# Fused two-layer block on one Trainium2 core: attention over two query chunks at a time, with the softmax division and the splitting of the context done in the attention stage

**Profiler page.** The page is one execution under the profiler, slowest core; times in us unless marked ns, Lnnn a source line. Parts: engine busy times, 40 slices in busy tenths (PEclk is TensorE's granted clock), DMA queues, the critical chain, the costliest instruction groups (busy, mean ns, idle before and its releaser), DMA issues. The chain is left out here.

```text
span 3938.0 us, 61391 instructions
## 1 busy us (share of the span) xinstructions
PE 3610.3 (92%) x17724; PEld 2260.9 (57%) x17724; DVE 2339.6 (59%) x4632; ACT 1501.8 (38%) x2626; POOL 1981.5 (50%) x977
## 2 busy tenths in 40 slices
PE   6799998699699999999999999999995769999998
PEld 3677776477444444444444444444432558888887
DVE  3354646344498888888888888888843832222222
ACT  2111111222016666666666666666673112111111
POOL 1344443343116666666666666666674723333333
PEclk7899999799869999999999999999997889999999
DMA  6432231445630222220222221122005920000000
GB/s 239 136 101 90 77 115 54 150 176 208 176 66 12 61 60 64 61 62 18 55 63 61 61 64 35 37 62 60 12 12 187 293 104 33 32 32 32 32 32 33
DMA packets 178954, 320.80 MB, mean 81 GB/s; under 512 B 53795, under 2 KB 70339, under 8 KB 168775
## 3 DMA queue, kind: packets, MB, share of 16 engines
q1 hardware_dynamic: 170437, 311.39, 27.4%
q10 hardware_dynamic: 8256, 6.29, 0.7%
HBM read 219.44 MB, written 103.95 MB: 82 GB/s over the span
## 5 line engine op out<-in xcount | busy, mean ns | idle before, releaser
L1348 POOL TENSOR_TENSOR probs<-probs 128x1024 f32<-128x1024 f32 x512 | 1220.7, 2386 | 737.7 <-ACT probs L1251 737.4
L1251 ACT ACTIVATE probs<-ps 128x512 f32<-128x512 f32 x2048 | 1102.0, 601 | 676.8 <-PE ps L1162 449.6
L1289 DVE TENSOR_REDUCE mx<-ps 128x1 f32<-128x512 f32 x1344 | 872.0, 684 | 135.0 <-PE ps L1157 133.6
L1157 PE MATMUL ps<-k,q 126*128 126x512 f32 x2048 | 802.4, 427 | 40.9 <-DMA v<-v_d 32.4
L1162 PE MATMUL ps<-q,k 128*128 128x512 f32 x2048 | 801.3, 425 | 9.3 <-issue 6.4
L1162 PEld LDWEIGHTS ps<-q,k 128*128 128x128 f32 x2048 | 372.2, 189 | 519.2 <-DVE mx L1289 202.9
L1172 PE MATMUL ps<-probs,v 128*32 128x512 f32 x4096 | 546.9, 606 | 26.3 <-ACT cx L1233 24.2
L1284 DVE CUSTOM_DVE_ANT_0 trash<-ps,wide 128x512 f32<-128x512 f32 x704 | 472.1, 685 | 70.3 <-PE ps L1157 63.2
L1157 PEld LDWEIGHTS ps<-k,q 126*128 126x128 f32 x2048 | 398.4, 196 | 183.7 <-DVE mx L1284 39.7
L1856 POOL TENSOR_TENSOR u_lo<-u,u_hi 128x512 fp32r<-128x512 f32 x128 | 175.9, 1376 | 447.3 <-DVE u_hi L1806 447.3
L1310 DVE TENSOR_TENSOR ps<-ps,wt 128x256 f32<-128x256 f32 (+2 forms) x704 | 276.6, 438 | 177.6 <-PE ps L1162 177.5
(11 more groups left out here) (213 smaller groups left out, 4816.7 us busy)
## 6 DMA issues: line engine op xcount, KB each, us to landing
rb<-ratio_d SPq DMA_DIRECT2D x128, 128.0 KB, 5.3
q<-q_hi_d SPq DMA_DIRECT2D x32, 512.0 KB, 8.4
k<-k_hi_d SPq DMA_DIRECT2D x32, 512.0 KB, 11.0
ctx_t_d<-cx SPq DMA_DIRECT2D x128, 128.0 KB, 2.3
x<-x_d SPq DMA_DIRECT2D x16, 1024.0 KB, 5.7
xk<-in_x_t SPq DMA_DIRECT2D x8, 1024.0 KB, 11.9
xt<-in_x_chunks SPq DMA_DIRECT2D x8, 1024.0 KB, 7.6
y<-in_x_tiles SPq DMA_DIRECT2D x8, 1024.0 KB, 5.3
```

The source lines that it names most:

```text
L1157: pe.matmul(out, q[0:MROW, u, a, qt * P:(qt + 1) * P], k[0:MROW, u, a, kc * CH:(kc + 1) * CH], start=True, stop=True).then_inc(unit_mm, 1)
L1251: act.activation(pe_ring[:, t % RING, a, :], bank(n, u, at["score", t, a]), ACT.Exp).then_inc(exp_done, 1)
L1289: dve.tensor_reduce(out, scores, AX.X, ALU.max).then_inc(unit_max, 1)
L1348: pool.tensor_tensor(pp[:, d % ADDED, :, :], pe_ring[:, 2 * d % RING, :, :], pe_ring[:, (2 * d + 1) % RING, :, :], ALU.add).then_inc(added, 1)
```

**Timings so far.**

| what | value |
|---|---|
| time, median of 3 | 3941.0 us (3940.73 to 3942.49) |
| profiled execution, own time | 3939.8 us |
| its span | 3938.0 us |
| mean granted TensorE clock | 0.955 |
| PE busy over the span | 3610.3 us (92%) |
| DVE / ACT / POOL busy | 59% / 38% / 50% |
| attention's last DMA issue, 4 stores of sums | 2987.07 us |
| the projection's first load issued | 2992.48 us |

**Computes.**

```python
scores = einsum('bqhd,bkhd->bhqk', qh, kh) / sqrt(32)
scores = scores + transpose(rel_table[_rel_bucket(n)], (2, 0, 1))[None]
attn = softmax(scores, axis=-1)
ctxv = einsum('bhqk,bkhd->bqhd', attn, vh).reshape(B, n, 512)
x = x + g_msa[:, None, :] * (ctxv @ w_out + b_out)
```

**Modification.** The two query chunks 2h and 2h + 1 now alternate step by step over the 16 key tiles (a half, h = 0 or 1). The four row groups of the product bank hold (chunk 2h, head 0), (chunk 2h, head 1), (chunk 2h + 1, head 0), (chunk 2h + 1, head 1), each summed over all keys. The sums of a half go to DRAM, come back as 128 x 16 values, are inverted on VectorE, go out again and are broadcast over 32 partitions. GpSimd multiplies the context by them, ScalarE writes the upper part, GpSimd the lower part, and both parts are stored. SyncE issues these transfers of the previous half ahead of the loads of pair n + 2. The projection loads the two parts straight into the operands of its matmuls. The vector engine's program peels its first pair off the loop.

```diff
+        HALF = STEP // 2
+        QD, QQ = HALF // 2, HALF // 4
...
+        def tile(t):
+
+            return t // HALF * 2 + t % 2, t % HALF // 2
+
         def segment(t):
 
-            qc, kt = t // QB, t % QB
+            qc, kt = tile(t)
...
-        TAKE_AT = {(c + 1) * QB + 2: c for c in range(NQC - 1)}
+        INVERT_AT, SCALE_AT, UPPER_AT, LOWER_AT = 16, 24, 29, 30
...
-            def store(n, qc):
-                sp.wait_ge(av_taken, n * NQC + (qc + 1) + START)
-                for i in range(2):
-                    sp.dma_start(g["ctx_t"][i][bass.ds(n // PB, 1), bass.ds((n % PB) * (2 * HD), 2 * HD), qc * CH:(qc + 1) * CH]
-                                 .rearrange("o p s -> p (o s)"), cx[2 * HD * i:2 * HD * (i + 1), qc % 2, :]).then_inc(cx_out[qc % 2], 16)
-                sp.wait_ge(sum_taken, n * NQC + (qc + 1) + START)
+            def invert(n, h):
+                sp.wait_ge(sum_taken, n * 2 + h + 1 + START)
+                sp.dma_start(g["sums"][bass.ds(n * 2 + h, 1), :, :].rearrange("o i s -> (o i) s"), sx[0:P:HD, :]).then_inc(sx_out, 16)
+                sp.wait_ge(sx_out, n * 32 + (16 * h + 16) + START)
+                sp.dma_start(rc[:, :], g["sums"][bass.ds(n * 2 + h, 1), :, :].rearrange("o i (j x) -> (o i j) x", x=4 * CH // P)).then_inc(rc_in, 16)
+
+            def spread(n, h):
+                sp.wait_ge(rc_done, n * 2 + h + 1 + START)
+                sp.dma_start(g["inverse"][bass.ds(n * 2 + h, 1), :, :].rearrange("o i (j x) -> (o i j) x", x=4 * CH // P), rc[:, :]).then_inc(rc_out, 16)
+                sp.wait_ge(rc_out, n * 32 + (16 * h + 16) + START)
                 for i in range(4):
-                    sp.dma_start(g["sums"][i // 2][bass.ds(n * 2 + i % 2, 1), qc * CH:(qc + 1) * CH],
-                                 sx[HD * i:HD * i + 1, qc % 2, :]).then_inc(sx_out[qc % 2], 16)
+                    sp.dma_start(sx[HD * i:HD * i + HD, :], g["inverse"][bass.ds(n * 2 + h, 1), i, :].to_broadcast([HD, CH])).then_inc(ix_in, 16)
+
+            def store(n, h):
+                sp.wait_ge(cx_lo_done, n * 2 + h + 1 + START)
+                for part, src in ((g["ctx_hi"], cx_hi), (g["ctx_lo"], cx_lo)):
+                    for j in range(2):
+                        qc = 2 * h + j
+                        sp.dma_start(part[bass.ds(n // PB, 1), bass.ds((n % PB) * (2 * HD), 2 * HD), qc * CH:(qc + 1) * CH]
+                                     .rearrange("o p s -> p (o s)"), f32(src[2 * HD * j:2 * HD * (j + 1), :])).then_inc(cx_out, 16)
 
             def pair(n, u, ahead, last):
+                begun = not isinstance(n, int) or n > 0
+                if begun:
+                    store(n - 1, 0)
+                    invert(n - 1, 1)
+                    spread(n - 1, 1)
                 if ahead:
                     sp.wait_ge(av_mm, n * DUOS + A0 + START)
                     load(n + 2, (u + 2) % SETS)
-                for qc in range(NQC):
-                    if qc == NQC - 1 and not last:
-                        maxima(n + 1, (u + 1) % SETS)
-                    store(n, qc)
+                if begun:
+                    store(n - 1, 1)
+                invert(n, 0)
+                spread(n, 0)
+                if not last:
+                    maxima(n + 1, (u + 1) % SETS)
...
+            store(PAIRS - 1, 0)
+            invert(PAIRS - 1, 1)
+            spread(PAIRS - 1, 1)
+            store(PAIRS - 1, 1)
+            sp.wait_ge(cx_out, 128 * PAIRS + START)
...
             def product(n, u, d):
-                qc, kd = d // QD, d % QD
+                h, kd = d // QD, d % QD
                 if kd == 0:
-                    pe.wait_ge(av_taken, n * NQC + qc + START)
+                    pe.wait_ge(av_taken, n * 2 + h + START)
                 pe.wait_ge(exp_done, n * (2 * STEP) + (4 * d + 4 + E0) + START)
                 for i in range(4):
                     t, a = 2 * d + i // 2, i % 2
-                    mm = pe.matmul(av[HD * i:HD * i + HD, :], v[:, u, t % QB, HD * a:HD * a + HD],
+                    mm = pe.matmul(av[HD * i:HD * i + HD, :], v[:, u, kd, HD * a:HD * a + HD],
                                    pe_ring[:, t % RING, a, :], start=kd == 0, stop=kd == QD - 1)
                 mm.then_inc(av_mm, 1)
 
             def total(n, f):
-                qc, kf = f // QQ, f % QQ
+                h, kf = f // QQ, f % QQ
                 if kf == 0:
-                    pe.wait_ge(sum_taken, n * NQC + qc + START)
+                    pe.wait_ge(sum_taken, n * 2 + h + START)
                 pe.wait_ge(added, n * DUOS + (2 * f + 2 + A0) + START)
                 for i in range(4):
                     mm = pe.matmul(sums[HD * i:HD * i + HD, :], ones[:, :], pp[:, (2 * f + i // 2) % ADDED, i % 2, :],
...
-            def take_products(n, qc):
-                act.wait_ge(cx_out[qc % 2], n * (32 * (NQC // 2)) + 32 * (qc // 2) + START)
-                act.wait_ge(av_mm, n * DUOS + ((qc + 1) * QD + A0) + START)
-                act.activation(cx[:, qc % 2, :], av, ACT.Copy).then_inc(av_taken, 1)
-
-            def take_sums(n, qc):
-                act.wait_ge(sx_out[qc % 2], n * (64 * (NQC // 2)) + 64 * (qc // 2) + START)
-                act.wait_ge(sum_mm, n * QUADS + ((qc + 1) * QQ + Q0) + START)
-                act.activation(sx[:, qc % 2, :], sums, ACT.Copy).then_inc(sum_taken, 1)
+            def take_products(n, h):
+                if not isinstance(n, int) or n > 0:
+                    act.wait_ge(cx_lo_done, n * 2 + (h - 1) + START)
+                act.wait_ge(av_mm, n * DUOS + ((h + 1) * QD + A0) + START)
+                act.activation(cx[:, h, :], av, ACT.Copy).then_inc(av_taken, 1)
+
+            def take_sums(n, h):
+                act.wait_ge(scaled, n * 2 + h + START)
+                act.wait_ge(sum_mm, n * QUADS + ((h + 1) * QQ + Q0) + START)
+                act.activation(sx[:, :], sums, ACT.Copy).then_inc(sum_taken, 1)
+
+            def upper(n, h):
+                act.wait_ge(cx_out, n * 128 + 64 * h + START)
+                act.wait_ge(scaled, n * 2 + h + 1 + START)
+                act.activation(cx_hi[:, :], cx[:, h, :], ACT.Copy).then_inc(cx_hi_done, 1)
...
+                        if a == 0 and t % 4 < 2:
+                            act.wait_ge(added, n * DUOS + ((t - RING) // 4 * 2 + t % 4 + 1 + A0) + START)
                         if segment(t):
                             act.wait_ge(band_added, n * n_adds + (ADDS[t] + a + 1) + START)
...
+            def invert(n, h):
+                dve.wait_ge(rc_in, n * 32 + (16 * h + 16) + START)
+                dve.reciprocal(rc[:, :], rc[:, :]).then_inc(rc_done, 1)
...
+            def scale(n, h):
+                pool.wait_ge(av_taken, n * 2 + h + 1 + START)
+                pool.wait_ge(ix_in, n * 128 + (64 * h + 64) + START)
+                pool.tensor_tensor(cx[:, h, :], cx[:, h, :], sx[:, :], ALU.mult).then_inc(scaled, 1)
+
+            def lower(n, h):
+                pool.wait_ge(cx_out, n * 128 + 64 * h + START)
+                pool.wait_ge(cx_hi_done, n * 2 + h + 1 + START)
+                pool.tensor_tensor(cx_lo[:, :], cx[:, h, :], f32(cx_hi[:, :]), ALU.subtract).then_inc(cx_lo_done, 1)
+
             def pair(n):
+                begun = not isinstance(n, int) or n > 0
                 for d in range(DUOS):
-                    if d % 2 == 0:
+                    f, j = d // 2, d % 2
+                    if j == 0:
                         pool.wait_ge(sum_mm, n * QUADS + ((d - ADDED) // 2 + 1 + Q0) + START)
-                    pool.wait_ge(exp_done, n * (2 * STEP) + (4 * d + 4 + E0) + START)
-                    pool.tensor_tensor(pp[:, d % ADDED, :, :], pe_ring[:, 2 * d % RING, :, :],
-                                       pe_ring[:, (2 * d + 1) % RING, :, :], ALU.add).then_inc(added, 1)
+                    pool.wait_ge(exp_done, n * (2 * STEP) + (2 * (4 * f + 2 + j) + 2 + E0) + START)
+                    pool.tensor_tensor(pp[:, d % ADDED, :, :], pe_ring[:, (4 * f + j) % RING, :, :],
+                                       pe_ring[:, (4 * f + 2 + j) % RING, :, :], ALU.add).then_inc(added, 1)
+                    for h, m in ((0, n - 1), (1, n)):
+                        if 2 * d == HALF * h + SCALE_AT and (h or begun):
+                            scale(m, 1 - h)
+                        if 2 * d == HALF * h + LOWER_AT and (h or begun):
+                            lower(m, 1 - h)
...
             def load_context(n, s):
-                for part, dst in zip(g["ctx_t"], (c, c_odd)):
-                    sp.dma_start(dst[:, s, :, :], part[bass.ds(n // NCH, 1), :, bass.ds((n % NCH) * CH, CH)]
+                for part, dst in ((g["ctx_hi"], c_hi), (g["ctx_lo"], c_lo)):
+                    sp.dma_start(f32(dst[:, s, :, :]), part[bass.ds(n // NCH, 1), :, bass.ds((n % NCH) * CH, CH)]
                                  .rearrange("o (k p) s -> p (o k) s", p=P)).then_inc(c_in[s], 16)
-
-            def load_inverse(n, s):
-                for h in range(HB):
```

(166 more changed lines are left out.)

5 lines of the change are left out of this document (removed).

**Outcome.** Slower: a run takes 0.72% more time than it did.

| | before | after |
|---|---|---|
| time, median | 3941.7 us (3940.7 to 3942.8) | 3971.7 us (3963.1 to 3975.8) |
| ratio | | 1.0072 (95% interval 1.006 to 1.0084) |
| span of the profiled execution | 3938.0 us | 3974.0 us |
| mean granted TensorE clock | 0.955 | 0.952 |

What follows compares the result with a forecast made beforehand. The prediction took TensorE to bound attention and transfers the context projection. It wrote 3941 - 12 (handovers) - 32 (projection) + 9 (end of attention) = 3888 us, put 12 us higher at 3900 us, range 3880 to 3925 us.

Steps and rivals of the forecast that it cites:

- the same 12 us on top: Whole kernel: margin added for the projection's next limit probably taking some back and attention perhaps winning less, giving 3900 us.
- the term for attention: Product bank in attention: 32 halves in place of 64 chunks shorten TensorE's 24.2 us wait for ScalarE's copy, saving about 12 us.
- fits beside TensorE: Attention: GpSimd's small multiplications and subtractions, a tiny reciprocal and some DMA cost nothing, GpSimd being busy 131 of 200 us.
- The way named for a slower kernel: Attention: GpSimd waits for inverses, 2 us per half, and the 12 us saving goes too: 3964 us; slower had chance 0.07.
- The handovers: Attention: half of the product bank's handovers to ScalarE's copy go, saving about 12 us of TensorE's 24.2 us wait.
- The end of attention: Last half normalised there: four small transfers, three passes and issue, about 12 us, less some 3 us of stores: 9 us added.
- The projection: Context projection: 8.4 MB of broadcast loads of inverses go, 26 us, plus 6 us of opening chain: 32 us saved.
- the 6 us put down for that: Projection's opening: sums, reciprocal, 8.1 us store and 12 us load of inverses go, partly hidden behind the weight load.

**Why the forecast of a faster kernel was wrong.**

The forecast was 3900 us (3880 to 3925); 3971.7 us were measured, against 3941.7 us before.

**The sum** was also added up wrongly: 3941 - 12 - 32 + 9 is 3906 us, not 3888 us, and with the same 12 us on top the forecast would have been 3918 us. It would still have named a faster kernel.

**The main cause.** Once in each pair of heads, two small VectorE operations on the row maxima, a cast from SBUF to SBUF and a subtraction of two SBUF tiles, now meet two GpSimd additions that run back to back. The cast takes a median of 642 ns and the subtraction 2295 ns (181 ns and 193 ns before). VectorE's next band addition comes late, TensorE stands for 1.7 to 1.9 us, and in 11 of 15 pairs its clock then falls to 1.2 GHz for 3.4 us. Of the 3.5 us that this adds to a pair, the clock is about 1 us: with GpSimd's added work cut to one column, pairs with the stall took 119.0 us where the clock stayed up and 120.0 us where it fell, against 116.4 us with the two operations issued later as well. With these two operations issued about two steps later, and nothing else changed, the subtraction took 193 ns, an ordinary pair 116.3 us instead of 119.8 us, and the kernel 3923.6 us: 48 us came back and the kernel was faster than before the change (ratio 0.995). The Trainium skill, SBUF — State Buffer, section "SBUF: two separate sides", states that VectorE and GpSimd share one pair of ports as an exclusive lock, which a GpSimd operation that reads SBUF, or a VectorE operation with two SBUF inputs or in a 2-port mode, holds for the whole instruction while the other waits. The traces agree: the two operations that such a rule names ended with GpSimd's additions, while the reduction (286 ns) and the transpose (211 ns) just ahead of them, beside the same additions, were not delayed.

**The step that failed** is the term for attention: 12 us less for the handovers, and nothing at all for the new order of the steps. From its first to its last exponential attention took 1893.3 us instead of 1826.3 us, 67 us more. The only look at the other engines was that the added work "fits beside TensorE, as GpSimd is busy for 131 of 200 us", and a busy share says nothing of when GpSimd is busy. The added work itself does fit: with the two operations issued later and this work cut to one column, an ordinary pair stayed at 116.4 us. What the forecast never looked at is that the new order also changes which probabilities are added, and when. Steps t and t + 2 belong together now, so the inputs of two additions are ready one step apart (a step is about 1.9 us, a 64th of a pair), less than the 2.4 us that an addition lasts, and the two run as one block of 4.7 us, where there had been single ones of 2.4 us with gaps. VectorE's operations had sat in such a gap, in the pair shown with 0.05 us to spare. That the kernel before was nearly free of the collision (only the casts of its last three pairs were held up, to 336 to 434 ns) was luck of the old order.

**The way named for a slower kernel** was that GpSimd would stand at the multiplication until the inverses had landed, at 2 us for each half, 3964 us in all (3982 us with the sum put right). It did not: up to the last half the idle time before the multiplications is 0.0 us. The direction was right only in that GpSimd's order of work did the harm; the victim was VectorE, not GpSimd. That 3964 us lies near the measured 3971.7 us is chance.

**The handovers**, 12 us expected from halving them. The waits went from 24.2 us to 2.7 us. But with the collision taken away an ordinary pair still took 116.3 us, 0.8 us more than the 115.5 us of before. Time on record as one engine's wait is not what the stage gains when the wait goes. The new order gave it back elsewhere. In that kernel TensorE stood 17.4 us before the matmuls for the row maxima, 11.8 us of it for ScalarE's exponentials (6.2 us before the change), and these matmuls were busy for 733.2 us instead of 718.1 us. What in the order does this is open: GpSimd's added work is excluded by the run without it, and the order by itself was not tried.

**The loops.** The forecast passed over the peeled first pair of VectorE's loop. With all loops jumping back at the same place, ScalarE stood 5.1 to 5.7 us there (2.7 to 2.9 us before) and the clock fell for 6.8 us. With VectorE's loop jumping at the start of pairs 6 and 9 alone, the changed kernel took 7.9 us less, and 4.6 us less once the collision was gone. Neither difference is clear of noise by its interval, and this loop has one jump fewer than before the change; the shorter pairs in the traces speak for a small real cost.

**The end of attention**, 9 us expected, measured 15.5 us. The parts named for it (four transfers at 2.3 us, three passes of up to 1.4 us, 1 us of issue) come to as much as 14.4 us, not 12 us, before today's stores are taken off. The chain of transfers there is serial. From the issue of the last sums to the multiplication, four transfers in a row took 8.8 us, but the first also waited 1.9 us behind the stores of the half before, and behind the last stores comes the end of the stage.

**The projection**, 32 us expected, measured 51.5 us: the direction and the limit were right, the term was too small. The stage moved 39.6 MB instead of 48.8 MB, which is 29 us at the old 321 GB/s. The rest, some 23 us, is not bytes. TensorE's first product came 11 us after the first load instead of 34 us, because the chain of sums, inverses and division was gone from the opening; the 6 us put down for that was the mis-sized part.

Taken together: -51.5 us in the projection, +15.5 us at the seam, +72.4 us up to the end of attention, and with the collision removed only +18.3 us of the last. Of the 72.4 us, 3.6 us lie ahead of attention's first exponential (1160.0 us against 1156.4 us). The seven kernels traced differ there by up to 6.6 us, and no run explains it.

**What to carry to other kernels.**

Before changing the order of GpSimd's work, look up when VectorE copies within SBUF or reads two SBUF tiles, and what GpSimd does at that moment: follow the small tiles, not only the costly groups. A 0.2 us operation that falls behind a 2.4 us one matters when the next operation on the same engine feeds a nearly saturated TensorE: the stall of less than 2 us made a pair 2.6 us longer, and where the clock fell behind it, about 1 us more. And count matmuls in equal stretches of two traces: a busy share of 97 to 98% in both hid a loss of 3.7% of the matmuls (1093 against 1053).

**What the runs showed of the hardware.**

- A 128x32 VectorE subtraction beside a GpSimd addition of 128x1024 values took up to 2301 ns in place of 193 ns and ended 0.05 to 0.06 us behind it in all 15 pairs. A reduction (286 ns) and a transpose (211 ns) of one SBUF tile were not delayed. VectorE operations that read PSUM kept their times (684 and 683 ns for the maximum of 512 columns, 438 and 437 ns for the band addition, before and after), although GpSimd was busy for 131 of 200 us before and 132 of 200 us after.
- The clock fell after a single gap of TensorE of 1.7 us in a stage that was busy to 97%, and was back after 3.4 us. It did so behind 11 of 15 such gaps; behind the other 4, of 1.7 to 1.9 us, it stayed up.
- Where the loops jump back, TensorE stood 1.9 to 2.2 us before and after the change, and ScalarE 5.1 to 5.7 us with all loops in phase and 2.7 to 2.9 us with VectorE's loop one pair ahead. The pair with the jump took 5.8 us more than an ordinary one then (125.6 against 119.8 us), and 2.4 us more before the change (117.9 against 115.5 us).
